# GpSimd's two row scatters parted within a pipeline step

### What does this kernel compute?

```python
def reference(x, ctx, g_xattn, g_ffn, w_out, b_out, Wg, W1, b1, W2, b2):
    x = x + tanh(g_xattn) * attention(ctx, ctx, layernorm(x), w_out, b_out)   # 16 heads of 8
    xt = layernorm(x).reshape(T, d)                                           # T = 32 * 128 rows
    logits = xt @ Wg                                                          # 8 experts, each row goes to 2
    idx1, idx2 = first and second largest of logits
    # every row is written into the places of its two experts, in order of arrival
    xe = xe.at[idx1, pos1].add(xt * keep1[:, None])
    xe = xe.at[idx2, pos2].add(xt * keep2[:, None])
    ye = gelu(xe @ W1 + b1) @ W2 + b2
    return x + tanh(g_ffn) * (ye[idx1, pos1] * w1 + ye[idx2, pos2] * w2)
```

### What was edited?

The loop over the two scatters becomes a function that is called twice in a step. The first scatter stays first in GpSimd's step; the second goes behind the bias, the values and the first power, ahead of the copy of ids and the second power. The waits ahead of the first scatter cover both. No other engine's program is changed.

```diff
+            def scatter(d, i):
+                nc.gpsimd.indirect_dma_start(
+                    xs_dram, bass.IndirectOffsetOnAxis(ap=slot_i[:, d % NX, i:i + 1], axis=0),
+                    xrow[:, d % NX, i, :], None).then_inc(row_out[d % NX], 16)
+
             def step(t, n, x, a, m, b, p, q, c, w, r, k, d):
                 if d is not None:
                     pool.wait_ge(slot_done, at(d, 1, 1))
                     pool.wait_ge(ids_done, at(d, 1, 1))
                     pool.wait_ge(xn2_ready, at(d, 1, 1))
-                    for i in range(2):
-                        nc.gpsimd.indirect_dma_start(
-                            xs_dram, bass.IndirectOffsetOnAxis(ap=slot_i[:, d % NX, i:i + 1], axis=0),
-                            xrow[:, d % NX, i, :], None).then_inc(row_out[d % NX], 16)
+                    scatter(d, 0)
                 if x is not None:
...
                     pool.wait_ge(ln1_var, at(n, 1, 1))
                     nc.gpsimd.tensor_tensor(rstd1[:, n % 2:n % 2 + 1], ve1[:, n % 2:n % 2 + 1], neg_half[:, :],
                                             ALU.pow).then_inc(ln1_rstd, 1)
+                if d is not None:
+                    scatter(d, 1)
                 if c is not None:
```

### What did one profiled run look like?

How to read it: one execution, slowest core, us unless ns; L and a number is a source line. 1 busy time by engine, 2 the same in 40 slices (tenths; PEclk the granted TensorE clock), 3 DMA queues, 4 the chain that set the end, 5 groups by cost and what they waited for, 6 DMA issues and landing times.

```text
span 401.0 us, 13832 instructions
## 1 busy us (share of the span) xinstructions
PE 315.3 (79%) x4010; PEld 255.1 (64%) x4011; DVE 274.5 (68%) x1088; ACT 223.6 (56%) x660; POOL 222.2 (55%) x368
## 2 busy tenths in 40 slices
PE   0488999999999999977402999999999999999200
PEld 0245666666666666655302989999999998999200
DVE  4757999999999999975771455455555544455296
ACT  1358887777777778854001655555555545555141
POOL 4422457777777777667830355555545545445262
PEclk9999999999999999999555999999999999999755
DMA  6943342212222200000112122222122212121296
GB/s 162 291 143 111 114 128 77 71 64 80 84 80 82 82 30 30 29 30 28 49 59 68 48 59 58 62 58 66 58 63 59 63 55 61 57 65 34 81 360 187
DMA packets 40332, 33.91 MB, mean 85 GB/s; under 512 B 5046, under 2 KB 33112, under 8 KB 40288
## 3 DMA queue, kind: packets, MB, share of 16 engines
q1 hardware_dynamic: 35360, 24.65, 20.9%
q0 software_dynamic: 4352, 8.43, 6.0%
q10 hardware_dynamic: 576, 0.26, 0.2%
HBM read 18.02 MB, written 15.83 MB: 84 GB/s over the span
## 4 chain that ended last, share of the span: by engine, by line
PE 39%; POOL 18%; issue 12%; DMA 10%; DVE 7%; ACT 2%; SPq 1%; POOLq 0%; DVEq 0%; ACTq 0%
PE main_scores L667 14%; PE main_scores L681 13%; POOL expert_rows L426 11%; DMA choice_rows<-y_s,dest 7%; PE main_scores L600 3%; POOL rstd L453 3%; PE mixed L641 2%; DVE x_all L878 2%; DVE x_all L882 2%; PE max_scores L658 2%; POOL rstd L446 1%; POOL values L442 1%; POOL x_all L433 1%; DMA yc<-choice_rows 1%; PE mixed L615 1%
## 5 line engine op out<-in xcount | busy, mean ns | idle before, releaser
L466 POOL DMA_INDIRECT choice_rows<-y_s,dest x72 | 80.1, 1112 | 90.2 <-DVE y_s L859 79.3
L531 ACT ACTIVATE hT<-main_scores,ex_cur 128x128 f32<-128x128 f32 x288 | 82.3, 369 | 76.8 <-PE main_scores L667 67.2
L667 PE MATMUL main_scores<-xtT,ex_cur 128*128 128x128 f32 x576 | 81.6, 285 | 2.2 <-DVE xtT L854 1.4
L737 DVE TENSOR_REDUCE negmax<-max_scores 128x8 bf16<-128x1024 f32 x64 | 77.7, 1213 | 8.0 <-PE max_scores L568 7.9
L681 PE MATMUL main_scores<-w_sb,hT 128*128 x576 | 80.6, 283 | 0.4 <-ACT hT L531 0.4
L667 PEld LDWEIGHTS main_scores<-xtT,ex_cur 128*128 128x128 f32 x576 | 71.2, 194 | 8.7 <-DVE xtT L854 6.9
L426 POOL DMA_INDIRECT expert_rows<-xrow,slot_i x64 | 64.1, 1002 | 16.9 <-issue 16.1
L681 PEld LDWEIGHTS main_scores<-w_sb,hT 128*128 128x128 f32 x576 | 69.8, 191 | 1.8 <-issue 0.6
L849 DVE COPY ex_cur<-ex_sb 128x644 f32 x72 | 35.8, 498 | 51.2 <-issue 37.5
L513 ACT ACTIVATE probs<-main_scores 128x1024 f32<-128x1024 f32 x64 | 62.0, 1021 | 8.4 <-issue 5.0
L600 PE MATMUL main_scores<-qT,kT 32*128 32x512 f32 x256 | 38.4, 667 | 4.3 <-ACT mT L489 3.9
(11 more groups left out here) (132 smaller groups left out, 488.6 us busy)
## 6 DMA issues: line engine op xcount, KB each, us to landing
xt<-expert_rows SPq DMA_DIRECT2D x72, 64.5 KB, 1.8
choice_rows<-zeros SPq DMA_DIRECT2D x16, 256.0 KB, 2.2
yc<-choice_rows SPq DMA_DIRECT2D x16, 256.0 KB, 5.4
ex_sb<-in_L_ffn_W_dram SPq DMA_DIRECT2D x4, 512.0 KB, 5.0
w_sb<-in_L_ffn_W_dram SPq DMA_DIRECT2D x4, 512.0 KB, 4.5
out_dram<-x_all SPq DMA_DIRECT2D x8, 256.0 KB, 3.8
x_all<-in_x_dram SPq DMA_DIRECT2D x5, 384.0 KB, 6.6
ctx_all<-in_ctx_dram SPq DMA_DIRECT2D x5, 384.0 KB, 6.4
```

The lines of the kernel that those rows point to most:

```text
L466: nc.gpsimd.indirect_dma_start(y_dram, bass.IndirectOffsetOnAxis(ap=dest[:, v, :], axis=0), y_s[:, v, :], None, bounds_check=last_row, oob ...
L531: last = nc.scalar.activation(hT[:, v % 2, c, :], H_BANK[v % 2][:, c * P:c * P + P], ACT.Gelu, bias=ex_cur[:, v, FF + D + c:FF + D + c + 1])
L667: last = nc.tensor.matmul(H_BANK[v % 2][:, c * P:c * P + P], ex_cur[:, v, c * P:c * P + P], xtT[:, v % 2, :], start=True, stop=True)
L737: V.tensor_reduce(negmax[:, m % 3, 2 * h:2 * h + 2, 0:J], S_ALL[:, :].rearrange("p (g j k) -> p g j k", g=2, j=J), AX.X, ALU.max, negate=T ...
```

### How fast was the old version?

| what | value |
|---|---|
| median time of 3 runs | 402.1 us |
| the profiled execution's own time, and its span | 402.86 us, 401.0 us |
| busy over the span: PE, VectorE, ScalarE, GpSimd | 79%, 68%, 56%, 55% |
| step with scatters, 119.99 to 125.17 us: VectorE, PE, ScalarE, GpSimd busy | 5.08, 4.89, 4.14, 4.04 us |
| the 64 scatters (L426): busy, mean of one | 64.1 us, 1002 ns |
| a step with scatters, from VectorE's first maximum to the next | 119.60 to 124.77 us |
| a step without scatters, likewise | 51.30 to 56.62 us |

### What was expected?

The prediction took VectorE to set the pace, its wide instruction slowed by the bias: 21 steps at 0.15 us make 3.2 us, and 402.1 + 3.2 = 405.3 us, range 403.4 to 406.4 us.

### Did it help?

The edit cost 0.78% of the run time.

The kernel after takes 406.26 us (median of 10 runs, 405.25 to 407.53) and the kernel before, in the same comparison, 403.12 us (10 runs, 401.52 to 404.51). The ratio is 1.0078, with a 95% interval of 1.0055 to 1.0101: slower, by 3.14 us between the medians. The profiled execution took 406.83 us, with a span of 404.9 us.

A forecast was written before the change was run, and what follows sets the result against it.

The forecast's parts named there:

- The pace: VectorE's instructions run back to back, 5.17 us per step; GpSimd idles 0.60 us, so moving its work alone shortens nothing.
- The fill: In steps without scatters the bias starts 0.05 us ahead of the wide instruction, which takes 0.57 us; steps last 5.32 us.
- The sum: The 21 steps with both scatters and a bias (t = 10 to 30), each 0.15 us longer, add 3.2 us.
- the strongest reason for no loss: The first scatter ends late enough that the bias misses the wide instruction; time stays 402.2 us; within 0.5% chance 0.14.
- The level: Whole kernel: 402.1 us before the change plus 3.2 us gives 405.3 us.

### Why was the prediction right?

**The cause.** The change lets GpSimd begin its add of the bias 0.03 us ahead of VectorE's 256-column subtract-and-multiply (the wide instruction), which then takes 0.57 us instead of 0.41. VectorE sets the pace of the pipeline, so a step takes 5.33 us instead of 5.17. That happened in 19 steps: 3.2 us, and the kernel went from 403.12 to 406.26 us. With the bias alone moved between the scatters the kernel took 406.55 us, where the kernel before took 402.83 in that series, and with the scatters parted but GpSimd's first power (of the first layernorm's variance, which VectorE makes behind the wide instruction) put ahead of the bias, so that the two miss each other, it took 402.09 us.

**The pace.** The prediction said that VectorE is never idle in a step and GpSimd has slack. Right. GpSimd waited 0.60 us per step for the second layernorm's variance before and still 0.36 us after; nothing it does later in the step came to bind. The chain of waits before ran through GpSimd for nearly the whole step and was no guide to the price: over the whole execution the scatters stood for 11% of the span in it, and moving one of them far, without the meeting of bias and wide instruction, cost nothing. After the change that chain goes more through VectorE, 12% of the span where it was 7%, and less through GpSimd, 14% where it was 18%.

**The fill.** The prediction took the new order, and what it costs, from the fill, the steps at the start. Right, and it carried the size. These steps of the kernel before had no scatters, the bias went right after `xn`, and the same wide instruction took 0.57 us there. The steps after the change repeat that to 0.01 us.

**The sum.** 21 steps at 0.15 us were to make 3.2 us. Right in sum, and in that a little lucky: 19 steps lost about 0.167 us each in the wide instruction (0.575 instead of 0.408 us), which is 3.2 us as well; the medians differ by 3.14 us. The two that escaped did so in the way that the prediction named as the strongest reason for no loss, the bias coming after the wide instruction. In the first of the 21 that was the scatter ahead of it, which took 1.20 us; in the last one the wide instruction came 0.20 us earlier in its step.

**The level.** 405.3 us were predicted and 406.26 measured, from a base of 402.1 us. In the comparison itself the kernel before took 403.12 us, so the 1 us between is the base and not the step.

**What the meeting is.** The prediction took its 0.15 us from rows and named no mechanism. A bias of twice the columns, 0.72 us instead of 0.45, made the wide instruction 0.85 us long instead of 0.57, and the kernel 411.97 us: VectorE's instruction stands until GpSimd's is over and ends about 0.16 us later. With two copies in the place of the bias, two steps show the same of a copy: where it ended 0.30 us after the wide instruction's start, that took 0.46 us. The Trainium skill, in "SBUF — State Buffer", section "Who interferes with whom", says that GpSimd shares a pair of SBUF ports with VectorE, that a `tensor_scalar` of VectorE can take that pair in some of its modes, and that whichever comes first has it for its whole instruction while the other blocks fully. The trace agrees with the blocking (0.28 us longer for 0.27 us more of bias), and with the order where the bias came 0.21 us behind (the wide instruction took its 0.40 us, the bias 0.50 instead of 0.45); which mode the wide instruction ran in, no row shows. The same page of the Trainium skill says that on trn2 a `tensor_reduce` never contends. The second maximum, a `tensor_reduce`, took 1.22 us with the bias beside it and, in the kernel after, without; but it reads its scores from PSUM, so this agrees without testing a reduce that reads SBUF.

### What carries over to other kernels?

Moving work on an engine with slack is not free: ask which instruction of the engine that sets the pace will run at that moment, and whether the two meet. Look in the trace for steps where the new order already exists, such as the fill of a pipeline, and compare the intervals between the pacing engine's starts there with those of the steady steps. Where two such instructions meet, put another instruction of the engine with slack first, one that must wait for the pacing engine anyway: here the first power ahead of the bias kept the new place of the scatter and took the 3 us away.

### What did the runs show that was not expected?

The meeting costs less than the length of the first instruction. Against its 0.40 us when nothing is beside it, the wide instruction lost 0.17 us to a bias of 0.45 us, 0.45 us to one of 0.72 us, and 0.02 us or less to two copies that began 0.16 us ahead of it and took 0.41 us together: what counts is how long GpSimd still runs after the wide instruction has started, less some 0.24 us.

The order of the recorded starts isn't quite what decides. A copy that began 0.04 to 0.05 us behind the wide instruction still held it up, by 0.06 us, while a bias that began 0.18 to 0.21 us behind it cost it nothing and took 0.05 to 0.09 us longer itself. Between 0.05 and 0.18 us no row of an add or a copy shows the outcome.

Parting the scatters cost GpSimd almost nothing. Before, the second one followed after a gap of 0.30 us and took 0.96 us; after, it follows the power after 0.20 us and takes 1.05 us, 1.26 and 1.25 us together.
